# Attention loop: the last two score-maximum groups one slot earlier, their operand made within slot 7

**Profiler page.** How to read it: one execution, slowest core, us unless ns; L and a number is a source line. 1 busy time by engine, 2 the same in 40 slices (tenths; PEclk the granted TensorE clock), 3 DMA queues, 4 the chain that set the end, 5 groups by cost and what they waited for, 6 DMA issues and landing times.

```text
span 516.5 us, 7305 instructions
## 1 busy us (share of the span) xinstructions
PE 390.5 (76%) x2252; PEld 266.6 (52%) x2252; DVE 297.0 (57%) x810; ACT 187.0 (36%) x376; POOL 173.2 (34%) x249
## 2 busy tenths in 40 slices
PE   2232699669988999822259788888788999999980
PEld 1221457458876888721125444444667555556660
DVE  3999458645566543798774487844876222222243
ACT  1761574614433342110529545556321121112110
POOL 9432453475544505774435202212014000000032
PEclk9955699869999999985557999999889999999995
DMA  7917810045545642332930300112702011111114
GB/s 230 309 54 208 256 56 2 0 103 164 164 129 152 118 122 83 104 102 64 413 123 1 127 38 2 32 32 90 236 11 94 9 48 53 42 42 41 32 54 130
DMA packets 46758, 52.54 MB, mean 102 GB/s; under 512 B 5017, under 2 KB 41633, under 8 KB 46722
## 3 DMA queue, kind: packets, MB, share of 16 engines
q1 hardware_dynamic: 42162, 39.62, 23.7%
q0 software_dynamic: 4560, 12.46, 9.5%
HBM read 38.83 MB, written 13.24 MB: 101 GB/s over the span
## 4 chain that ended last, share of the span: by engine, by line
PE 50%; DVE 27%; issue 7%; POOL 6%; DMA 5%; ACT 4%; POOLq 0%; DVEq 0%
PE ps L2045 10%; PE ps L1578 9%; PE ps L1784 8%; PE ps L2064 5%; DVE mx L1377 4%; PE ps L1800 4%; PE ps L1935 3%; PE ps L1593 2%; POOL y L647 2%; PE ps L1595 2%; PE ps L1594 2%; DVE X L1255 2%; DVE X L1233 1%; PE ps L1709 1%; ACT XN L713 1%
## 5 line engine op out<-in xcount | busy, mean ns | idle before, releaser
L638 POOL DMA_INDIRECT x<-tokens,src_i x47 | 45.2, 962 | 35.0 <-PE ps L1578 29.0
L2045 PE MATMUL ps<-WG,xtT 128*128 x120 | 56.4, 593 | 0.5 <-ACT xtT L955 0.5
L1784 PE MATMUL ps<-W,x0T 128*128 x188 | 50.0, 390 | 1.7 <-issue 1.7
L1377 DVE TENSOR_REDUCE mx<-ps 128x4 f32<-128x1024 f32 x32 | 38.6, 1220 | 19.3 <-PE ps L1892 19.2
L691 POOL DMA_INDIRECT XN<-expert_out,slot_i x8 | 7.9, 988 | 105.6 <-DMA expert_out<-yt 103.5
L1545 DVE TENSOR_TENSOR ht<-QC,ps 128x512 f32<-128x512 f32 x15 | 10.3, 687 | 54.1 <-ACT QC L964 54.1
L919 ACT ACTIVATE PT<-ps 128x1024 f32<-128x1024 f32 x32 | 32.7, 1026 | 22.6 <-PE ps L1914 22.5
L647 POOL DMA_INDIRECT y<-expert_out,slot_i x32 | 31.3, 977 | 27.0 <-DMA expert_out<-y 17.6
L1784 PEld LDWEIGHTS ps<-W,x0T 128*128 128x128 f32 x188 | 36.5, 196 | 7.0 <-issue 2.1
L1935 PE MATMUL ps<-PT,V 128*32 128x256 f32 x256 | 34.3, 387 | 2.4 <-DVE X L1420 1.2
L1314 DVE COPY h0T<-ps 128x128 f32<-128x128 f32 x47 | 13.7, 292 | 33.9 <-PE ps L1578 33.8
(11 more groups left out here) (312 smaller groups left out, 893.9 us busy)
## 6 DMA issues: line engine op xcount, KB each, us to landing
WG<-in_L_ffn_gate_up_proj SPq DMA_DIRECT2D x8, 1024.0 KB, 8.1
W<-in_L_ffn_we SPq DMA_DIRECT2D x48, 128.0 KB, 2.9
expert_out<-y SPq DMA_DIRECT2D x47, 128.0 KB, 1.9
WD<-in_L_ffn_down_proj SPq DMA_DIRECT2D x8, 512.0 KB, 8.3
dispatched<-QXT SPq DMA_DIRECT2D x1, 1920.0 KB, 8.1
xt<-dispatched SPq DMA_DIRECT2D x15, 128.0 KB, 2.2
expert_out<-yt SPq DMA_DIRECT2D x15, 128.0 KB, 1.7
CX<-in_ctx SPq DMA_DIRECT2D x1, 1024.0 KB, 5.6
```

The lines of the kernel that those rows point to most:

```text
L638: nc.gpsimd.indirect_dma_start(out=x0[i % XBUF][:], out_offset=None, in_=xn_d.ap(), in_offset=bass.IndirectOffsetOnAxis(ap=src0_i[:, i:i + ...
L1377: nc.vector.tensor_reduce(mx[:, c2, 4 * q:4 * q + 4].rearrange("p (i two) -> p two i", two=2), ps[:, bank:bank + 2, :].rearrange("p a (i m ...
L1784: ins = nc.tensor.matmul(ps[:, i % 2, 0:2 * P], x0T[i % 2][:, k, :], W0[:, e, k, :], start=(k == 0), stop=(k == KC - 1))
L2045: ins = nc.tensor.matmul(ps[:, 2 * (i % 2) + half, :], xtT[i % 2][:, k, :], WG[:, e, k, half * I1:(half + 1) * I1], start=(k == 0), stop=( ...
```

**Starting point.**

- time, median of 3 runs: 518.48 us (518.13 to 523.1)
- profiled execution, its own time: 518.28 us
- its span: 516.5 us
- TensorE busy, share of the span: 390.5 us (76%)
- VectorE busy: 297.0 us (57%)
- ScalarE busy: 187.0 us (36%)
- GpSimd busy: 173.2 us (34%)
- chain that ended last, by engine: TensorE 50%, VectorE 27%, waiting for nothing shown 7%, GpSimd 6%, DMA 5%, ScalarE 4%
- score maxima, 32 reductions: 38.6 us, 1220 ns each, 256 to 336 us

**Reference program.**

```python
q = _qdq(x) @ _qdq(wq).T + bq          # 16 heads of 16
kv = cond @ wkv.T + bkv
k, v = jnp.split(kv, 2, axis=-1)
attn = jax.nn.softmax(jnp.einsum('bnhd,bmhd->bhnm', q, k) * scale, axis=-1)
o = jnp.einsum('bhnm,bmhd->bnhd', attn, v).reshape(B, N, C)
out = _qdq(o) @ _qdq(wp).T + bp
```

**Modification.** On TensorE, the seventh group of the next batch (index 6) is made at the end of slot 5 and the eighth (index 7) in slot 6; slot 7 has no group. On VectorE, both maxima are taken in slot 6, ahead of `attention_out(b, 0)`, and the operand is made at the start of slot 7, which puts it behind `attention_out(b, 0)`.

```diff
--- before.py
+++ after.py
@@ -1444,8 +1444,13 @@
             max_operand(0)
             for b in range(B):
                 for r in range(HP):
-                    if b + 1 < B:
+                    if b + 1 < B and r == 6:
+                        score_max(b + 1, 6)
+                        score_max(b + 1, 7)
+                    elif b + 1 < B and r != 7:
                         score_max(b + 1, r)
+                    if b + 1 < B and r == 7:
+                        max_operand(b + 1)
                     if b >= 2 and r == 0:
                         tail(b - 2, 4)
                     if b >= 2 and r == 2:
@@ -1461,8 +1466,6 @@
                         tail(b - 1, 3)
                     if r == 6:
                         attention_out(b, 0)
-                if b + 1 < B:
-                    max_operand(b + 1)
             attention_out(B - 1, 1)
             tail(B - 1, 0)
             tail(B - 1, 1)
@@ -1985,8 +1988,8 @@
             for b in range(B):
                 for r in range(HP):
                     scores_t(b, r)
-                    if b + 1 < B:
-                        scores(b + 1, r)
+                    if b + 1 < B and r != 7:
+                        scores(b + 1, r if r < 6 else 7)
                     if b and r == 1:
                         turn_out(b - 1, 1)
                     if r == 5:
@@ -2001,6 +2004,8 @@
                         tail(b - 1, r - 3)
                     if r:
                         values(b, r - 1)
+                    if b + 1 < B and r == 5:
+                        scores(b + 1, 6)
                 if b + 1 < B:
                     max_rows(b + 1)
                 values(b, HP - 1)
```

**Estimate beforehand.** The prediction took the chain of waits alternating between TensorE and VectorE as the bound. It added +0.5 us at each of boundaries 1 to 2 and 2 to 3 and +0.3 us at 0 to 1: +1.3 us, 519.7 us, range 517.0 to 522.0.

**Outcome.** New time over old: 1.0092, so slower.

The changed kernel took 524.19 us (median of 20 runs, 521.49 to 525.97), the kernel before 519.13 us (20 runs, 516.03 to 523.1). The ratio is 1.0092, 95% interval 1.0073 to 1.011: about 4.8 us slower. The profiled execution of the changed kernel took 524.26 us with a span of 522.5 us, 6.0 us over the span before.

The account below looks back on a forecast made before the run.

Parts of the forecast that it names:

- the later query turn: Boundary of batch 0 to 1: query turn waits for the attention output, goes some 1.4 us later; slack leaves +0.3 us.
- the later operand: Boundaries 1 to 2 and 2 to 3: operand follows back-to-back maxima and attention output; +0.5 us at each.
- the ping-pong: Attention loop: score groups (0.39 us) and maxima (1.1 to 1.2 us) alternate on one bank pair; about 0.5 us VectorE idle.
- run later, filling the gap: TensorE, slot 6: after a stall before the seventh group, weighted sums (1.06 us each) fill its gap ahead of the turn.
- The rival: Experiments' Theory B, not in the prediction: VectorE's order is the loss; output put back gives ratio about 1.000; no chance given.
- The other side: TensorE's operand waits vanish, groups starting earlier; three boundaries gain 0.8 us each, 516.1 us; chance 0.03 for over 1% faster.

**Why the prediction was right in its direction and too small in its size.**

**The outcome.** The change made the kernel about 4.8 us slower (1.0092), where 1.2 us slower (519.7 after 518.48) was predicted with an upper bound of 522.0. The main cause is TensorE's half clock behind its stalls in slot 6. The three intervals from one batch's first transposed-score product to the next batch's were 67.44 us in all before and 72.47 us after. With unread products put into those stalls, and nothing else altered, they shrank to 69.64 us: 2.83 us of the 5.03 us that the profile had lost. A further 1.04 us was for the most part a VectorE instruction that had moved into a GpSimd instruction; with that one moved away as well the intervals were 68.60 us. The remaining 68.60 - 67.44 = 1.16 us is what the prediction had summed: the later query turn at the first boundary and the later operand at the other two. The measured times follow in the same steps: 1.0092, 1.0058 and 1.0019 of the kernel before. The intervals of the first (1.0073 to 1.011) and the last (0.9993 to 1.0046) don't touch; those of the first two do, so how much the filling alone returned is read from the one profile of each kernel.

**Right: the ping-pong and the later operand.** The prediction said that VectorE would wait about 0.5 us between the maxima, that the attention output would move behind them, and that the boundaries would lose 0.3, 0.5 and 0.5 us. The changed kernel's trace has the wait (0.49 us). With the clock held and the overlap gone, the boundaries lost 0.41, 0.41 and 0.34 us, 1.16 in all against 1.3 predicted. At the last two the turn of the row maxima then starts 0.06 us after the operand's end. The query turn of batch 0 was said to go 1.4 us later; counted from the loop's start it went from 17.05 to 18.58 us, 1.5 us later. At that boundary the operand was ready 2.87 us ahead of the turn, so the loss there is the query turn's, as predicted; the size of 0.41 us is less sure, since the half clock from ahead of the loop lasted some 0.3 us longer.

**Wrong: the weighted sums would "run later, filling the gap" at 1.06 us each.** The prediction named a stall of TensorE in slot 6 and took it as free, because TensorE had a gap later. It put the stall in front of the seventh group; in the trace it stands in front of the eighth, 1.85 us long in batches 1 and 2. It priced the work behind the stall by rows at full clock. In the trace the clock falls to 0.50 (1.2 GHz) behind the stall, the weighted sums behind it take 1.4 to 1.9 us, the gap is overfilled, and the turn at the boundary from batch 1 to 2 starts at 319.04 although its operand was ready at 317.85. Alone, the half clock cost 1.59, 1.11 and 0.13 us at the three boundaries; at the third it ran beside the overlap, and either would have made most of that delay. The Trainium skill, "TensorE: Matmul & The Clock Gate", section "What's actually happening", says that "the default state is throttled, and activity releases the throttle"; the trace agrees in so far as 0.50 stands behind idle stretches, but not behind each: 1.85 us of idle time with the attention output put back and 2.10 us in the kernel before were each followed by 1.00 once.

**Not in the prediction: the GpSimd instruction.** In the kernel before, a GpSimd instruction of 1.29 us, which splits a weight into two parts, began together with the last of the operand's instructions at the third boundary, and that one took no longer than 180 ns. In the changed kernel the split began at 341.58 us and the first of the operand's last four instructions at 341.73; it took 1161 ns instead of about 168, to the end of the split. With unread products in the stalls the same was seen (1165 ns), and with the split then moved to the next batch all took at most 176 ns and the third interval was 1.00 us shorter. The Trainium skill, "SBUF — State Buffer", section "SBUF: two separate sides", describes this as an exclusive lock on a shared pair of ports, where of a VectorE operation with two inputs in SBUF and a GpSimd operation that reads SBUF the later one waits for the earlier to end. The rows agree: the instruction had two such inputs, began second and lasted until the other's end.

**The rival.** VectorE's order could have been the whole loss. With the attention output put back between the maxima alone, the kernel took 1.0004 (0.997 to 1.0037) of the time before, so that order is where the loss begins. But that time is a balance: the first interval was 2.11 us under the kernel before (part of it the shorter half clock ahead of the loop), the second 0.11 us over it. The third was still 1.55 us over it, with the operand ready early and the clock at 0.50, and it fell by 1.43 us when the stall was filled. So the half clock costs time without the later operand. The order matters so much because in batch 0, with the groups moved, it also decides whether the query turn stalls TensorE for 2.10 us or 0.39 us, and at the last boundary whether the operand meets the split.

**The other side.** The prediction's way to a faster kernel, that waits for the operand vanish and each boundary gains 0.8 us, did not come: all three boundaries lost, even with the clock held (0.41, 0.41 and 0.34 us).

**What stays open.** A stall does not bring the half clock every time: with the attention output put back, a stall of 1.85 us was followed by the half clock in batch 2 and not in batch 1 of one execution; what decides is not shown. Each kernel has one profile, and of the other executions only the mean granted clock is on record. In the kernel before it lay between 0.886 and 0.892 or between 0.919 and 0.926 in all of 44 executions. In the changed kernel 14 of 20 lie outside both ranges, 10 of them below 0.886 and four from 0.908 to 0.914; with the stalls filled, without and with the split moved, 17 of 20 lie within them and the other three close by (0.894, 0.917 and 0.927). This speaks for falls in most executions of the changed kernel, which the filling undid. But the six changed executions within the ranges (521.68 to 524.78 us) were no faster than the rest (521.49 to 525.97 us), and a mean over the whole execution is too coarse to show a single fall. What the falls cost is therefore shown by the profiled executions and by the times of the filled kernels, not by the executions of the changed kernel among themselves.

**What to carry to other kernels.**

A stall of TensorE is not paid for by slack that comes later: if the clock falls behind it, the work that was to fill the slack takes longer (1.89 us instead of 1.06 at the most here), so price the work behind a new stall at both levels and give the chance of each. When a step in a software pipeline moves by half a microsecond, look through the neighbouring engine's instructions for the one that it will now overlap. Starts of the same instruction in successive iterations split a loss by stage more finely than whole times do.

**What was not expected of the hardware.**

With the attention output put back, the same stall of 1.85 us came twice in one execution. The clock stayed at 1.00 behind it once and fell to 0.50 once: 2.86 against 4.44 us for the same sequence. Before that, up to 3.7 us ahead of the stall's end, TensorE had idled for 0.35 us in the first case and for 1.23 us in the second; in the changed kernel the stall with 0.35 us of idle time ahead of it was followed by 0.50 too. In the kernel before, a stall of 2.10 us ahead of the query turn left it at 1.00. And 14 products in 0.93 us, put into a stall of 1.85 us, still left 1.08 to 1.09 us of idle time, yet no half clock was seen behind the six stalls filled this way.
